# Chunk 0's norm and decays on VectorE, own banks for key and query, 64-column constant products, experts and router on pairs of chunks from chunk 2 on

## The edit

- Units of the experts and of the router: chunks 0 and 1 alone as before, then the pairs 2-3, 4-5 and 6-7. A product of `up` then has 512 columns in place of two with 256, a gelu has 512 columns, a unit's gates are worked out for both chunks at once, and `down` fills a whole bank.
- `up` of a unit's first expert multiplies the high parts first and waits for the low part only ahead of its last two products.
- `keep_busy` writes 64 columns in place of 128, and there are 83 of them in place of 94.
- In chunk 0 the product with the decays (`wkv_in_first`) and the second norm's rows (`hn_first`) are on VectorE; the power of two columns that these rows need is taken first.
- Key and receptance of the mixing block are two steps with a semaphore each, and the value comes ahead of the key. In attention the query stands in one bank and the key's and value's differences in the other; the query and the output product no longer wait for the difference. The sum x1 of batch entry 0 begins ahead of the attention product, and its statistics are taken by batch entry.
- The order on every engine is written anew.

```diff
--- before.py
+++ after.py
-    UNITS = tuple((c, c + 1) for c in range(NC))
+    UNITS = ((0, 1), (1, 2), (2, 4), (4, 6), (6, 8))
...
             def rstd1(c):
                 wait(pool, xp_set, c + 1 - R)
-                wait(pool, hn_set, c + 1 - R)
+                if c == R:
+                    pool.wait_ge(hn_first_set, 1)
+                wait(pool, hn_set, c - R)
                 to_rstd(c, 1, 2)
+
+            def rstd1_first():
+                to_rstd(0, 1)
+
+            def rstd1_second():
+                pool.wait_ge(ln_var[1], 1)
+                pool.tensor_tensor(rstd[:, 1, 0, 1], var_eps[:, 1, 0, 1], neg_half[:, 1], ALU.pow).then_inc(rstd1_both, 1)
 
...
             def shifts(c):
+                if c == 0:
+                    pool.wait_ge(rstd1_both, 1)
                 pool.wait_ge(ln_rstd[1], c + 1)
                 pool.wait_ge(neg_mean_set, c + 1)
                 pool.tensor_tensor(shift[:, c % R], rstd[:, 1, c % R],
@@ -274,8 +289,7 @@
                                    ALU.mult).then_inc(shift_set, 1)
 
             def wkv_ins(c):
-                if c == 0:
-                    pool.wait_ge(tab_step, TAB_STEPS)
+                assert c > 0
                 pool.wait_ge(kv_set, c + 1)
...
             def q_copy(c):
-                act.wait_ge(kq_made, c + 1)
+                act.wait_ge(q_made, c + 1)
                 wait(act, qk_set, c + 1 - R)
-                affine(q_cols[:, c % R, :], QK[:, TB:N], 1.0, BQ).then_inc(q_set, 1)
+                affine(q_cols[:, c % R, :], QK[:, 0:TB], 1.0, BQ).then_inc(q_set, 1)
 
             def score_tanh(c):
                 act.wait_ge(score_made, c + 1)
                 wait(act, pv_set, c + 1 - R)
-                nc.scalar.activation(s_tanh[:, c % R, :], QK[:, 0:TB], ACT.Tanh,
+                nc.scalar.activation(s_tanh[:, c % R, :], QK[:, TB:2 * TB], ACT.Tanh,
                                      scale=0.5 * SCORE_SCALE).then_inc(s_tanh_set, 1)
...
+            mix_weights(); xnT_cols(0); k_copy(0); att_weights(); rout_weights(); r_gate(0); value_out_weights()
+            high_w1(0); xnT_cols(1); hnT_cols(0); xp_rows(0); q_copy(0); high_w1(1); k_copy(1); score_tanh(0)
+            high_w1(2); r_gate(1); high_w1(3); hn2T_cols(0); high_x(0); logits_copy(0); xnT_cols(2); gelu(0, 0)
...
             def keep_busy(n):
                 for _ in range(n):
-                    nc.tensor.matmul(D[1][:, 0:P], ones[:, :], ones[:, :], start=True, stop=True)
+                    nc.tensor.matmul(D[1][:, 0:P // 2], ones[:, :], ones[:, 0:P // 2], start=True, stop=True)
 
...
-            def make_kr(c):
+            def make_k(c):
                 if c == 0:
                     pe.wait_ge(mix_wT_set, 1)
                 pe.wait_ge(xnT_set, c + 1)
                 wait(pe, u_set, c)
-                project(KR[:, 0:N], mix_wT[:, 0, :], xnT[:, c % R, :])
-                project(KR[:, N:2 * N], mix_wT[:, 2, :], xnT[:, c % R, :]).then_inc(kr_made, 1)
+                project(KR[:, 0:N], mix_wT[:, 0, :], xnT[:, c % R, :]).then_inc(k_made, 1)
 
             def make_v(c):
                 if c == 0:
@@ -509,45 +516,52 @@
                 pe.wait_ge(xnT_set, c + 1)
                 project(TV[:, 0:N], mix_wT[:, 1, :], xnT[:, c % R, :]).then_inc(v_made, 1)
 
+            def make_r(c):
+                pe.wait_ge(k_set, c + 1)
+                project(KR[:, N:2 * N], mix_wT[:, 2, :], xnT[:, c % R, :]).then_inc(r_made, 1)
+
             def make_mix(c):
                 pe.wait_ge(mixed_set, c + 1)
-                pe.wait_ge(k_set, c + 1)
                 for b in range(B):
                     last = project(KR[:, b * P:(b + 1) * P], mixed[:, c % R, b * P:(b + 1) * P], mix_wT[:, 3, :])
                 last.then_inc(mix_made, 1)
 
             def turn_hn(c):
-                pe.wait_ge(hn_set, c + 1)
-                wait(pe, s_tanh_set, c)
+                if c == 0:
+                    pe.wait_ge(hn_first_set, 1)
+                else:
+                    pe.wait_ge(hn_set, c)
+                wait(pe, x1_set, c)
                 for b in range(B):
                     last = turn(QK[:, b * P:(b + 1) * P], hn[:, c % R, b, :])
                 last.then_inc(hn_turned, 1)
 
-            def make_kq(c):
+            def make_qo(c):
+                if c == 0:
+                    pe.wait_ge(att_wT_set, 1)
+                    pe.wait_ge(value_out_set, 1)
+                pe.wait_ge(hnT_set, c + 1)
+                wait(pe, logits_set, c)
+                project(QK[:, 0:TB], att_wT[:, 0, :], hnT[:, c % R, 2, :]).then_inc(q_made, 1)
+                project(AT[:, P:2 * P], hnT[:, c % R, 0, :], value_out_wT[:, :]).then_inc(o_made, 1)
+
+            def make_kv(c):
                 if c == 0:
                     pe.wait_ge(att_wT_set, 1)
                 pe.wait_ge(hd_set, c + 1)
-                project(QK[:, 0:TB], att_wT[:, 1, :], hnT[:, c % R, 1, :])
-                project(QK[:, TB:N], att_wT[:, 0, :], hnT[:, c % R, 2, :]).then_inc(kq_made, 1)
-
-            def make_vo(c):
-                if c == 0:
-                    pe.wait_ge(att_wT_set, 1)
-                    pe.wait_ge(value_out_set, 1)
-                pe.wait_ge(hd_set, c + 1)
                 wait(pe, logits_set, c)
-                project(AT[:, 0:P], att_wT[:, 2, :], hnT[:, c % R, 1, :])
-                project(AT[:, P:2 * P], hnT[:, c % R, 0, :], value_out_wT[:, :]).then_inc(vo_made, 1)
+                project(AT[:, 0:P], att_wT[:, 1, :], hnT[:, c % R, 1, :])
+                project(AT[:, 2 * P:3 * P], att_wT[:, 2, :], hnT[:, c % R, 1, :]).then_inc(kdvd_made, 1)
 
             def make_score(c):
                 if c == 0:
                     pe.wait_ge(heads_set, 2)
                 pe.wait_ge(qk_set, c + 1)
-                project(QK[:, 0:TB], head_ones[:, :], qk[:, c % R, :]).then_inc(score_made, 1)
+                project(QK[:, TB:2 * TB], head_ones[:, :], qk[:, c % R, :]).then_inc(score_made, 1)
 
             def make_att(c):
                 pe.wait_ge(pv_set, c + 1)
-                project(AT[:, 2 * P:3 * P], pv[:, c % R, :], att_wT[:, 3, :]).then_inc(att_made, 1)
+                project(QK[:, 2 * P:3 * P], pv[:, c % R, :], att_wT[:, 3, :]).then_inc(att_made, 1)
 
...
             def up(k):
                 e = k % E
                 first, end, width = tokens(k)
-                if e == 0:
-                    pe.wait_ge(x_lo_set, end)
                 if k < E:
                     pe.wait_ge(w1_lo_set, e + 1)
                 if k == 0:
@@ -575,13 +587,24 @@
                     pe.wait_ge(att_b_set, 1)
                 hi = x_hi[:, first:end, :].rearrange("p c n -> p (c n)")
                 lo = x_lo[:, first:end, :].rearrange("p c n -> p (c n)")
+                if e == 0:
+                    pe.wait_ge(x_hi_set, end)
+                    for t in range(FT):
+                        wait(pe, hid_set, FT * (k - 1) + t + 1)
+                        f = slice(t * P, (t + 1) * P)
+                        nc.tensor.matmul(Z[t][:, 0:width], w1_hi[:, e, f], hi, start=True, stop=False)
+                        nc.tensor.matmul(Z[t][:, 0:width], w1_lo[:, e, f], hi, start=False, stop=False)
+                    pe.wait_ge(x_lo_set, end)
+                    for t in range(FT):
+                        f = slice(t * P, (t + 1) * P)
+                        nc.tensor.matmul(Z[t][:, 0:width], w1_hi[:, e, f], lo, start=False, stop=True).then_inc(z_made, 1)
+                    return
                 for t in range(FT):
                     wait(pe, hid_set, FT * (k - 1) + t + 1)
-                    z = Z[t][:, 0:width]
                     f = slice(t * P, (t + 1) * P)
-                    nc.tensor.matmul(z, w1_hi[:, e, f], hi, start=True, stop=False)
-                    nc.tensor.matmul(z, w1_hi[:, e, f], lo, start=False, stop=False)
-                    nc.tensor.matmul(z, w1_lo[:, e, f], hi, start=False, stop=True).then_inc(z_made, 1)
+                    nc.tensor.matmul(Z[t][:, 0:width], w1_hi[:, e, f], hi, start=True, stop=False)
+                    nc.tensor.matmul(Z[t][:, 0:width], w1_hi[:, e, f], lo, start=False, stop=False)
+                    nc.tensor.matmul(Z[t][:, 0:width], w1_lo[:, e, f], hi, start=False, stop=True).then_inc(z_made, 1)
 
...
-            begin_busy(14); turn_mix_weights(); turn_xn(0); keep_busy(7); make_kr(0); make_v(0); turn_att_weights()
-            turn_rout_weights(); keep_busy(4); fold_value_out(); keep_busy(6); fold_att_bias(); keep_busy(6)
-            make_mix(0); turn_xn(1); keep_busy(4); make_kr(1); make_v(1); keep_busy(11); turn_hn(0); keep_busy(11)
-            make_kq(0); make_vo(0); keep_busy(2); make_mix(1); make_score(0); keep_busy(5); make_att(0)
-            keep_busy(23); turn_xn(2); keep_busy(1); turn_hn2(0); make_kr(2); make_logits(0); make_v(2); up(0)
-            turn_hn(1); up(1); down(0); make_kq(1); make_vo(1); up(2); make_score(1); down(1); up(3); down(2)
...
```

(108 more changed lines are left out.)

157 lines of the change are left out of this document (52 added, 105 removed).

## The computation

```python
# block 1: B=2, T=1024, C=128
xn = layernorm(x, gamma, beta)
k, v, r = xn @ Wk, xn @ Wv, xn @ Wr
kv = k * v
csum = cumsum(kv * td ** t_idx, axis=1)          # td = sigmoid(time_decay)
wkv = tf * kv + td * shifted(csum)               # tf = sigmoid(time_first)
x = layernorm_plain(x + (sigmoid(r) * wkv) @ Wo)

# block 2: attention over axis 0 (2 positions, causal), 16 heads of 8
hn = layernorm(x, ln1_w, ln1_b)
q, k, v = split(hn @ in_proj_w.T + in_proj_b)
x1 = x + softmax(mask(q @ k.T / sqrt(8))) @ v @ out_proj_w.T + out_proj_b
hn2 = layernorm(x1, ln2_w, ln2_b)
gates = top2_of(softmax(hn2 @ router_w.T))       # 8 experts, the two largest kept
hmid = gelu(einsum('th,ehf->tef', hn2, w1))      # E=8, F=256
y = einsum('tef,efh->th', hmid * gates[:, :, None], w2)
x = layernorm_plain(x + x1 + y)
```

## The kernel as it stood

| what | before |
|---|---|
| time, median of three | 171.21 us |
| the profiled execution's own time | 171.29 us |
| its span, first to last instruction | 169.6 us |
| mean granted TensorE clock | 0.990 |
| TensorE busy, page part 1 | 162.7 us (96%) |
| VectorE busy | 131.2 us (77%) |
| ScalarE busy | 88.9 us (52%) |
| GpSimd busy | 50.6 us (30%) |
| constant products (L456) | 188 passes, 94 products |
| mean of one on GpSimd: power `rstd` (L244), decay product `wkv_in` (L281) | 809 ns, 735 ns |
| mean of one on ScalarE: `hn` (L314, 128x128, two a chunk) | 485 ns |
| mean of one on VectorE: moments (L638), variance (L642), gated sum `res` (L898) | 163, 197, 345 ns |
| mean of one on VectorE: stats of `res` (L632) | 281 ns |

### Profiler output for the unedited kernel

How to read it: one execution, slowest core, us unless ns; L and a number is a source line. 1 busy time by engine, 2 the same in 40 slices (tenths; PEclk the granted TensorE clock), 3 DMA queues, 4 the chain that set the end, 5 groups by cost and what they waited for, 6 DMA issues and landing times.

```text
span 169.6 us, 4275 instructions
## 1 busy us (share of the span) xinstructions
PE 162.7 (96%) x1353; PEld 160.0 (94%) x1353; DVE 131.2 (77%) x583; ACT 88.9 (52%) x249; POOL 50.6 (30%) x85
## 2 busy tenths in 40 slices
PE   7999999999999999999999999999999999999970
PEld 7999999899999999999999999999999999999960
DVE  2766759599998898798888987997679887876452
ACT  3232660394586557635864676478543854364510
POOL 6330623350452604416214053062013511301001
PEclk9999999999999999999999999999999999999996
DMA  3439910000000000000110001000000011000101
GB/s 84 103 85 323 259 34 4 0 0 0 4 4 0 6 0 0 6 0 0 31 37 2 0 0 35 0 0 23 14 2 0 4 33 31 4 0 0 31 4 31
DMA packets 8437, 5.06 MB, mean 30 GB/s; under 512 B 1624, under 2 KB 7904, under 8 KB 8416
## 3 DMA queue, kind: packets, MB, share of 16 engines
q1 hardware_dynamic: 8352, 4.79, 10.2%
q0 software_dynamic: 64, 0.00, 0.0%
HBM read 3.74 MB, written 1.05 MB: 28 GB/s over the span
## 4 chain that ended last, share of the span: by engine, by line
PE 61%; DVE 1%; POOLq 0%; issue 0%; DVEq 0%
PE D L596 28%; PE Z L582 7%; PE Z L583 7%; PE Z L584 7%; PE KR L452 4%; PE AT L452 3%; PE QK L452 2%; PE TV L452 1%; PE AT L449 1%; PE QK L449 1%; DVE res L898 1%; POOLq L37 0%; PE TV L449 0%; DVE stats L632 0%; DVE res L647 0%
## 5 line engine op out<-in xcount | busy, mean ns | idle before, releaser
L596 PE MATMUL D<-w_sb,hid 128*128 128x128 f32 x512 | 67.5, 276 | 0.0
L413 ACT ACTIVATE hid<-Z 128x256 f32<-128x256 f32 x128 | 46.3, 383 | 39.3 <-PE Z L584 39.0
L596 PEld LDWEIGHTS D<-w_sb,hid 128*128 128x128 f32 x512 | 62.1, 192 | 0.0
L898 DVE SCALAR_TENSOR_TENSOR res<-D,gates,res 128x128 f32<-128x128 f32 x128 | 38.8, 345 | 12.4 <-PE D L596 11.5
L582 PE MATMUL Z<-x_hi,w_hi 128*128 128x256 f32 x128 | 42.1, 329 | 0.0
L244 POOL TENSOR_TENSOR rstd<-var_eps,neg_half 128x2 f32<-128x2 f32 (+1 forms) x32 | 25.9, 809 | 39.8 <-DVE var_eps L642 38.9
L583 PE MATMUL Z<-x_lo,w_hi 128*128 128x256 f32 x128 | 36.0, 281 | 0.0
L584 PE MATMUL Z<-x_hi,w_lo 128*128 128x256 f32 x128 | 35.9, 281 | 0.0
L456 PE MATMUL D<-ones 128*128 128x128 f32 x188 | 25.4, 293 | 1.0 <-POOL ones L209 1.0
L456 PEld LDWEIGHTS D<-ones 128*128 128x128 f32 x188 | 24.3, 208 | 1.1 <-POOL ones L209 1.0
L582 PEld LDWEIGHTS Z<-x_hi,w_hi 128*128 128x128 f32 x128 | 24.3, 190 | 0.4 <-issue 0.2
(11 more groups left out here) (105 smaller groups left out, 218.5 us busy)
## 6 DMA issues: line engine op xcount, KB each, us to landing
x_rows<-in_L_attn_x SPq DMA_DIRECT2D x8, 128.0 KB, 4.8
w_sb<-in_L_ffn_w SPq DMA_DIRECT2D x1, 1024.0 KB, 7.3
out<-res SPq DMA_DIRECT2D x8, 128.0 KB, 1.8
att_w<-in_L_ffn_in_proj_w SPq DMA_DIRECT2D x1, 192.0 KB
mix_w<-in_L_attn_Wk SPq DMA_DIRECT2D x1, 64.0 KB, 2.2
mix_w<-in_L_attn_Wv SPq DMA_DIRECT2D x1, 64.0 KB, 2.4
mix_w<-in_L_attn_Wr SPq DMA_DIRECT2D x1, 64.0 KB, 2.3
mix_w<-in_L_attn_Wo SPq DMA_DIRECT2D x1, 64.0 KB, 2.3
```

The costliest lines, as they stand in the source:

```text
L413: nc.scalar.activation(hid[:, k % HG, t, 0:width], Z[t][:, 0:width], ACT.Gelu).then_inc(hid_set, 1)
L596: last = nc.tensor.matmul(D[k % 2][:, b * P:(b + 1) * P], hid[:, k % HG, t, b * P:(b + 1) * P], w2_sb[:, e, t, :], start=(t == 0), stop=(t ...
L898: last = dve.scalar_tensor_tensor(out=res[:, c, b, :], in0=D[k % 2][:, n * P:(n + 1) * P], scalar=gates[:, c, b, e:e + 1], in1=res[:, c, b ...
```

## On the chip

New time over old: 1.0313, so slower.

The kernel after takes 176.34 us, the median of four runs (176.26 to 177.10), beside 171.28 us before in the same comparison: the ratio is 1.0313, with a 95% interval of 1.0275 to 1.0352. The change makes the kernel slower by 5 us. The forecast was 166.7 us, 163.0 to 170.0.

A forecast was written before the change was run, and what follows sets the result against it. TensorE was taken to bound the kernel, its queue full from the first expert product at 34.28 us, plus VectorE's tail. The sum was 171.2 - 6.5 + 1.3 - 1.7 + 1.6 + 0.8 = 166.7 us, range 163.0 to 170.0.

The forecast's parts named there:

- the first expert product 6.5 us earlier: Ahead of the first expert, chunk 0: less waiting behind constant products and a shorter chain take 6.5 us off the 34.28 us start.
- 0.4 us more: First expert product to last gated sum: chunk 2's key and value +1.3 us, paired experts -1.7 us, waits +0.8 us.
- the pairs, put at 1.7 us: TensorE's expert products: 512 columns take somewhat less than twice 256, so 24 paired experts save about 0.07 us each, 1.7 us.
- the tail: VectorE's end: four gated sums for two, 0.61 us more, and a second chunk's statistics, about 1 us more; 1.6 us together.
- strongest way to the other side: At the pairs: VectorE brings chunks 2 and 3 late, TensorE waits, narrower fillers lower the clock; 173 us, slower given 0.07.
- nearly all such delay: Chunk 0 before the first expert: ready work behind constant products wastes about 3.3 us at two places, about 1.5 at two others.
- Moved work: Behind the first expert: key and value of chunk 2 now stand there and come back as 1.3 us.
- Waits at the pairs: At chunks 2 and 3: both must be ready together while VectorE is nine tenths busy, adding 0.8 us of waits.

## Review

### Why the prediction was wrong

Two words are used below. The constant products, or filler, are products of a tile of ones that keep TensorE busy while it has no real work; they stand in its queue in order. A pass is one TensorE record, and a float32 product is two of them.

**What failed.** The forecast put the first expert product 6.5 us earlier; it came 1.1 us later (35.4 us in place of 34.3). That step failed, by 7.6 us. Of these, 3.7 us are a slow rate of TensorE for which the sum had no term, and 3.9 us are what the forecast took off for filler that still stood in the way (with wide constant products the new order brings the first expert product only 2.6 us earlier, and with 29 of them taken out another 4.6). From the first expert product to the last gated sum it forecast 0.4 us more, and 2.5 came, mostly because the pairs, put at 1.7 us, saved nothing. For the tail it forecast 1.6 us more, and 1.4 came.

**The main cause: with 64-column constant products TensorE stays at half its rate until about 15 us.** With them alone put into the kernel before, it took 175.07 us in place of 170.52 (ratio 1.0257, 1.023 to 1.0284), and the first expert product came at 38.3 us in place of 34.3. With 128 columns put back into the kernel after, it took 172.56 us in place of 176.34 (1.0112 of before in place of 1.0313), and the first expert came at 31.7 us in place of 35.4. By the records a pass takes 0.21 us at the start in every kernel. It takes 0.11 us from some moment between about 4 and 6.5 us on in the six kernels that begin with wide constant products, and from about 15 us on in the two that begin with narrow ones. What TensorE did before the late rise was the first real products of 256 columns, between 11 and 15 us; before the early one, wide constant products without a gap. The granted clock reads 1.00 in these stretches in both kernels, so it can't be seen from that column; that it is the clock is inferred from the ratio of two. The prediction named a falling clock with narrower fillers, but only inside its strongest way to the other side, and put 7 in 100 on slower as a whole; it gave the sum no term for it. Of this the Trainium skill says, on its page "TensorE: Matmul & The Clock Gate", in the section "What's actually happening", that the default state is the throttled one and that activity releases it; the trace agrees that TensorE begins slow (0.21 us a pass, then 0.11), and shows besides that being recorded as busy from 1.05 us on did not bring the release before about 15 us in the kernels with narrow filler.

**The filler did not get cheaper.** The prediction read rightly that real work stood behind filler in the kernel before (hn2, the rows of chunk 0's third norm, ready at 30.0 us and turned at 32.0), and took nearly all such delay as gone, without a price for the filler as changed. The rows give slightly more of this delay than it used, 5.2 us at four places in place of 4.8, which is not what failed. But 54 passes take 6.14 us with 64 columns and 6.19 us with 128: halving the columns saves nothing once the rate is up. What the two have in common is the weight load of 128 columns ahead of each pass; that it sets the time is inferred, as no run changed it alone. The Trainium skill's page "TensorE: Matmul & The Clock Gate", in "LDWEIGHTS (loading the stationary operand)", gives a load as its columns divided by 1.2, in ns, which makes an estimate of 107 ns for 128 columns; the 0.11 us from pass to pass at the fast rate agree, the 0.21 us at the slow one are twice that. And the counts were raised where it mattered: 27 constant products stand behind the attention product where 23 stood. In the kernel after hn2 is ready at 30.3 us and turned at 33.1, a loss of 2.8 us where it was 2.0. I could have read this ahead of the result: the counts are in the diff, and in the trace of the kernel before the four passes of 8 columns for the logits take 0.37 us, 0.09 us each, which shows how little the columns matter there.

**The shorter chain is real, and was hidden.** With 128 columns put back, the new order brings the first expert 2.6 us ahead of the kernel before. With 29 of the 83 constant products taken out as well it comes at 27.1 us, 7.2 us ahead, and the kernel takes 168.18 us, 0.9857 of before (0.9827 to 0.9886). These 7.2 us hold both the shorter chain and the filler that is out of its way. From the start of chunk 0's mix product to hn2 ready it takes 14.9 us before, 1.8 of them behind filler, and 11.3 us there; from these rows I estimate that the order itself shortens that part by about 1.8 us. The 6.5 us forecast for the start can thus be had, but only with the constant products cut; the change left them standing.

**Pairs save TensorE nothing.** The prediction gave them 1.7 us. A product of 512 columns takes 0.23 us and one of 256 takes 0.12; a paired expert takes 3.17 us, two single ones 3.18. The estimated 0.07 us an expert was 0.01. The time of these products goes by their columns, not by their number.

**Moved work: right in size.** Chunk 2's key, value and receptance now stand behind the first expert. Six passes of 256 columns at 0.21 us are 1.3 us, as forecast; key and value, which the forecast named, are only four of the six.

**Waits at the pairs: nearly right.** 0.8 us was forecast. TensorE waits once, 1.1 us at 58.6 us, for chunk 3's second norm, whose variance stood in VectorE's queue from 55.3 to 57.0 us behind other steps. The moved work (1.3 us) and this wait (1.1 us) make up 2.4 of the 2.5 us by which the stretch from the first expert to the last sum grew; the pairs took next to nothing off it.

**The tail: right.** 1.6 us more was forecast and 1.4 us came (5.5 to 6.9 us from the start of the last gated sum to the end): four sums in place of two, and chunk 7's statistics behind chunk 6's. With the last pair split into two units and wide constant products it went back to 5.4 us, but the time hardly fell (1.0083 of before against 1.0112, with overlapping intervals), because the single units' experts were held up in the middle by VectorE's sums (0.8 us).

The sum in spans: narrow products +3.7 us, the new order's start -2.6 us, the stretch behind it +2.5, the tail +1.4, together +5.0 of the 5.1 us.

### What to carry to other kernels

Filler for TensorE is there to bring it to its fast rate and to keep it there, and its price here was in passes and not in columns: with a 128-column weight load, a pass of 64 columns cost 0.11 us, as much as one of 128. At the start the narrow ones cost more still, as with them TensorE reached its fast rate only at about 15 us, and with wide ones between about 4 and 6.5 us. Keep the filler wide at the start, count it in microseconds of queue against the moment when the next real operand is ready, and read the rate from the number of products in a stretch, not from the granted clock. Fusing two products of 256 columns into one of 512 saved nothing on TensorE (0.23 us in place of twice 0.12), and a larger last unit lengthened what follows the last product by 1.4 us.

### What the runs showed of the hardware that I had not expected

- TensorE stayed at 0.21 us a pass from 1.05 us until about 15 us with 64-column constant products in front of the real ones, in two kernels with different orders, while its granted clock was recorded as 1.00 and it was recorded as busy throughout. With 128-column ones it reached 0.11 us between about 4 and 6.5 us, in six kernels; the moment differed between kernels with the same first products (the 28 passes that come first were through at 5.6 us in one and at 6.7 us in another).
- Once it was fast, it stayed so with 64-column products: 32 of them in 3.7 us and 54 in 6.1 us, with no slow pass behind them.
- With 29 of the 83 constant products taken out, TensorE waited for 0.7 us at 12.1 us and for 0.3 us at 16.0 us, and its passes still took 0.11 us afterwards.
